# Where the epsilon of two layer norms is added: VectorE or GpSimd

**Trace summary.** The page is one execution under the profiler, slowest core; times in us unless marked ns, Lnnn a source line. Parts: engine busy times, 40 slices in busy tenths (PEclk is TensorE's granted clock), DMA queues, the critical chain, the costliest instruction groups (busy, mean ns, idle before and its releaser), DMA issues.

```text
span 706.6 us, 40604 instructions
## 1 busy us (share of the span) xinstructions
PE 625.1 (88%) x16453; PEld 477.2 (68%) x16453; DVE 591.3 (84%) x1763; ACT 504.7 (71%) x1132; POOL 513.4 (73%) x694
## 2 busy tenths in 40 slices
PE   3798999999999778657999999999999999999995
PEld 1577878878788756544666666666666666666665
DVE  3465696777978489947999999999999999999993
ACT  3565697788976345515888788888788888788874
POOL 5354476667655167724888888888888888888887
PEclk9999666667666578857999999999999999999998
DMA  6022212111110000000000000000000000000000
GB/s 180 25 73 70 70 46 61 44 40 45 46 39 16 4 1 1 0 1 1 10 10 10 8 14 7 7 7 7 10 12 7 7 7 7 13 10 7 9 10 14
DMA packets 22366, 16.97 MB, mean 24 GB/s; under 512 B 14377, under 2 KB 20010, under 8 KB 22314
## 3 DMA queue, kind: packets, MB, share of 16 engines
q1 hardware_dynamic: 22314, 16.27, 8.5%
HBM read 9.84 MB, written 3.21 MB: 18 GB/s over the span
## 4 chain that ended last, share of the span: by engine, by line
PE 36%; POOL 21%; issue 17%; DVE 15%; ACT 7%; POOLq 1%; DMA 1%; DVEq 1%; SPq 0%; ACTq 0%
POOL yc L487 10%; PE ps L917 9%; PE ps L904 9%; POOL acc L493 8%; DVE ln_n L326 4%; DVE hl L850 4%; PE ps L888 4%; ACT hh L614 2%; PE ps L869 2%; POOL xt L336 2%; ACT ye L622 2%; ACT xa L603 1%; DVE smax L302 1%; PE ps L1044 1%; PE ps L870 1%
## 5 line engine op out<-in xcount | busy, mean ns | idle before, releaser
L850 DVE SCALAR_TENSOR_TENSOR hl<-ps,hh 128x512 f16<-128x512 f32 (+1 forms) x400 | 259.6, 669 | 6.1 <-ACT hh L614 2.7
L614 ACT ACTIVATE hh<-ps 128x512 f16<-128x512 f32 (+1 forms) x400 | 233.1, 587 | 37.7 <-PE ps L1044 37.2
L1059 PEld LDWEIGHTS ps<-f_h,hh 128*128 128x128 f16 x1600 | 147.5, 98 | 75.6 <-DVE hl L850 38.2
L1059 PE MATMUL ps<-f_h,hh 128*128 128x64 f16 x1600 | 182.0, 193 | 17.5 <-DVE hl L850 17.4
L1060 PE MATMUL ps<-f_l,hh 128*128 128x64 f16 x1600 | 182.0, 193 | 0.0
L1061 PE MATMUL ps<-f_h,hl 128*128 128x64 f16 x1600 | 182.0, 193 | 0.0
L1060 PEld LDWEIGHTS ps<-f_l,hh 128*128 128x128 f16 x1600 | 143.9, 98 | 19.9
L487 POOL TENSOR_TENSOR yc<-ye,comb 128x256 f32<-128x256 f32 (+1 forms) x200 | 130.1, 650 | 29.3 <-ACT ye L622 11.4
L1043 PE MATMUL ps<-xa,w_h 128*128 128x512 f16 (+1 forms) x400 | 151.2, 378 | 0.0
L1044 PE MATMUL ps<-xb,w_l 128*128 128x512 f16 (+1 forms) x400 | 150.9, 377 | 0.0
L1061 PEld LDWEIGHTS ps<-f_h,hl 128*128 128x128 f16 x1600 | 144.2, 98 | 0.0
(11 more groups left out here) (154 smaller groups left out, 1426.8 us busy)
## 6 DMA issues: line engine op xcount, KB each, us to landing
xf<-in_x SPq DMA_DIRECT2D x24, 224.0 KB, 3.6
xv<-xs SPq DMA_DIRECT2D x28, 112.0 KB, 2.0
out_dram<-acc SPq DMA_DIRECT2D x24, 128.0 KB, 2.0
stage<-in_f SPq DMA_DIRECT2D x12, 128.0 KB, 3.2
xf<-in_x SPq DMA_DIRECT2D x8, 112.0 KB, 2.7
stage<-in_fb SPq DMA_DIRECT2D x4, 128.0 KB, 3.3
late_consts<-in_late SPq DMA_DIRECT2D x1, 357.0 KB
score_tables<-in_tables SPq DMA_DIRECT2D x1, 344.0 KB, 5.2
```

The costliest lines, as they stand in the source:

```text
L614: nc.scalar.activation(hh[e % 2][:, m, 0:n], z_src(e, m, n), ACT.Relu).then_inc(S["h_hi"], 1)
L850: nc.vector.scalar_tensor_tensor(hl[e % 2][:, m, 0:n], z_src(e, m, n), 0.0, hh[e % 2][:, m, 0:n], ALU.max, ALU.subtract).then_inc(S["h_lo" ...
L1059: nc.tensor.matmul(dst, hi, f2_h[:, f * NM + m, :], start=False, stop=False, skip_group_check=True)
```

**Starting point.**

| what | value |
|---|---|
| time, median of 3 runs | 708.18 us (706.58 to 710.77) |
| the profiled execution's own time | 708.51 us |
| its span in the trace | 706.6 us |
| busy over the span: PE, DVE, ACT, POOL | 625.1, 591.3, 504.7, 513.4 us |
| gram stage, 250 to 305 us: DVE, POOL busy | 50.61, 41.61 us of 55.00 |
| expert stage, 330 to 690 us: PE, DVE, ACT, POOL busy | 341.53, 352.43, 291.62, 315.45 us of 360.00 |
| chain that ended last: PE, POOL, issue, DVE, ACT | 36, 21, 17, 15, 7% |
| of it, GpSimd's two expert operations (yc L487, acc L493) | 10 and 8% of the span |

**Computes.**

```python
def _layernorm(x, axis=-1, eps=1e-05):
    m = jnp.mean(x, axis=axis, keepdims=True)
    v = jnp.var(x, axis=axis, keepdims=True)
    return (x - m) / jnp.sqrt(v + eps)
...
    h = _L0_tok_ref(x, ...)                      # window attention
    h = jnp.concatenate([cls_tok broadcast, h], axis=1)
    h = h + _L0_attn_ref(_layernorm(h), ...)     # linear attention
    h = h + _L0_ffn_ref(_layernorm(h), ...)      # 8 experts, top 2
    return h
```

**Patch.** The operation that adds epsilon leaves VectorE's queue, in both layer norms. GpSimd takes it in front of its power, as an addition of two tensors, for which a column tile `eps_col` is filled once at the start; GpSimd's power then waits for its own addition.

```diff
--- before.py
+++ after.py
@@ -73,6 +73,7 @@
         gw_sb, gb_sb, ww_sb, th_sb, ph_sb = gw_sb[0:C], gb_sb[0:C], ww_sb[0:C], th_sb[0:C], ph_sb[0:C]
         left_sb, right_sb, right_b = sb("left", [C + 1, 2 * P]), sb("right", [P, C]), sb("right_b", [1, C])
         half_neg = sb("half_neg", [P, NT])
+        eps_col = sb("eps_col", [P, NT])
         w1_h = sb("w1_h", [P, E * HID], F16)
         w1_l = sb("w1_l", [P, E * HID], F16)
         f2_h = sb("f2_h", [P, E * NM, C], F16)
@@ -310,12 +311,9 @@
                 ins = nc.vector.bn_aggr(ln_m[u][0:w, t, :], ln_s[u][0:w, t, :])
             ins.then_inc(S["lmean"], 1)
 
-        def ln_epsilon(dve, m, u, w, nt):
-
-            dve.wait_ge(S["lmean"], m)
-            nc.vector.tensor_scalar(ln_v[u][0:w, 0:nt], ln_m[u][0:w, 0:nt, 1], EPS, None, ALU.add).then_inc(S["lveps"], 1)
-
         def ln_rstd(pool, m, u, w, nt):
+            pool.wait_ge(S["lmean"], m)
+            nc.gpsimd.tensor_tensor(ln_v[u][0:w, 0:nt], ln_m[u][0:w, 0:nt, 1], eps_col[0:w, 0:nt], ALU.add).then_inc(S["lveps"], 1)
             pool.wait_ge(S["lveps"], m)
             nc.gpsimd.tensor_tensor(ln_r[u][0:w, 0:nt], ln_v[u][0:w, 0:nt], half_neg[0:w, 0:nt],
                                     ALU.pow).then_inc(S["lrstd"], 1)
@@ -408,7 +406,7 @@
 
         @block.gpsimd
         def _(pool):
-            fills = [(half_neg[:, :], -0.5),
+            fills = [(half_neg[:, :], -0.5), (eps_col[:, :], EPS),
                      (one_rows[:, :], 0.0), (x1t_t[:, B * TW:B * TW + P], 0.0)]
             fills += [(t[:, :, P:P + 2], 1.0) for t in xt] + [(t[C:P, :], 0.0) for t in xb]
             fills += [(t[r:r + 1, :], 1.0) for t in xb for r in (64, 96)] + [(one_rows[r:r + 1, :], 1.0) for r in (0, 32)]
@@ -737,14 +735,11 @@
                     dve.wait_ge(S["lnorm"], r - 1)
                 ln_moments(dve, r + 1, u, w, nt)
 
-            def epsilon1(r, u, w, nt):
-                ln_epsilon(dve, r + 1, u, w, nt)
-
             def normal1(r, u, w, nt):
                 if past(r, 2):
                     dve.wait_ge(S["llo"], r - 1)
                 ln_normalise(dve, kept_rows(r, w), r + 1, u, w, nt)
-            blocks_of(dve, [(moments1, 2), (stats1, 1), (epsilon1, 2), (normal1, 3)])
+            blocks_of(dve, [(moments1, 2), (stats1, 1), (normal1, 3)])
 
 
             dve.wait_ge(S["g_done"], G1 + 1)
@@ -786,9 +781,6 @@
             def moments(r, u, w, nt):
                 ln_moments(dve, r + (G1 + 2), u, w, nt)
 
-            def epsilon(r, u, w, nt):
-                ln_epsilon(dve, r + (G1 + 2), u, w, nt)
-
             def normal(r, u, w, nt):
                 dve.wait_ge(S["llo"], r + G1)
                 ln_normalise(dve, h2[u][0:w, 0:nt, :], r + (G1 + 2), u, w, nt)
@@ -849,7 +841,7 @@
                     dve.wait_ge(S["h_hi"], r * CH + (c + 1))
                     nc.vector.scalar_tensor_tensor(hl[e % 2][:, m, 0:n], z_src(e, m, n), 0.0, hh[e % 2][:, m, 0:n],
                                                    ALU.max, ALU.subtract).then_inc(S["h_lo"], 1)
-            expert_blocks(dve, [(MIXED, mixed), (STATS, stats), (MOMENTS, moments), (EPSILON, epsilon), (NORMAL, normal),
+            expert_blocks(dve, [(MIXED, mixed), (STATS, stats), (MOMENTS, moments), (NORMAL, normal),
                                 (GSCORES, gate_scores), (COMPARE, compare), (AHEAD, ahead), (COUNT, count), (SELECT, select),
                                 (TOTAL, total), (WEIGH, weigh)], chunk)
 
@@ -857,7 +849,7 @@
         @block.tensor
         def _(pe):
             pe.wait_ge(S["split"], 1)
-            pe.wait_ge(S["zeros"], 13)
+            pe.wait_ge(S["zeros"], 14)
 
             nc.tensor.matmul(bank(7)[:, 0:C], bias_v[:, :], w2_f, start=True, stop=True).then_inc(S["vb_done"], 1)
```

**Effect.** The kernel now needs 0.75% more time.

| | before | after |
|---|---|---|
| median of the runs | 708.79 us (706.58 to 710.77, 6 runs) | 715.54 us (712.82 to 716.74, 6 runs) |
| ratio, 95% interval | | 1.0075 (1.0045 to 1.0106) |
| span of the profiled execution | 706.6 us | 713.1 us |
| first power on GpSimd starts at | 251.4 us | 252.3 us |
| from there to the end of the span | 455.2 us | 460.8 us |

The kernel became slower. A round is the distance from one power to the next in the gram stage, a block the distance from the sum of expert 0 to the same sum of the next block; the means are over 19 rounds and ten blocks from the middle of each stage, where they repeat. The gram stage gained: from the first power to the first expert-0 sum it takes 327.55 - 252.34 = 75.21 us instead of 329.31 - 251.39 = 77.92.

A forecast was written before the change was run, and what follows sets the result against it. VectorE and GpSimd were both taken as full; the bound would move from VectorE to GpSimd at nearly the same period. Savings up to 7.4 and 4.8 us, taken back by GpSimd, summed to about zero: 708.5 us, range 702 to 715.

The forecast's parts named there:

- its relief, up to 7.4 us: Expert stage: VectorE, busy 352.43 of 360.00 us, loses one 0.31 us operation per block, worth up to 24 x 0.31 = 7.4 us.
- GpSimd's least time for a block: Expert stage: would go from 14.72 to about 15.05 us, against 15.08 today, taking back what VectorE gives up.
- about zero: Both stages: the bound moves from VectorE to GpSimd at nearly the same period, so the sum is about zero.
- The size of the addition: GpSimd, both stages: about 0.25 us at 4 elements; with a gap of 0.1 us, estimated at 0.3 to 0.35 us.
- The forecast of 2.11 us: Gram stage: GpSimd would need 0.65 + 0.11 + 1.02 + 0.33 = 2.11 us, as much as a round takes now.
- The way in which it was to end 7 us slower: Both stages: addition costs 0.5 us, GpSimd passes today's period by 0.15 us in 48 blocks and rounds; 715 us.

**Why the prediction was wrong on the cause, and where it was near.**

The main cause of the outcome, +0.75% (0.45 to 1.06%): in the expert stage GpSimd's new addition stands in a closed loop that sets the time of a block (one pass over 512 tokens through all 8 experts). The loop runs from the weighting of expert 3's output through GpSimd's queue (addition, power, five more experts' outputs, low part of the next layer norm), TensorE's transpose and the hidden units behind it, and ScalarE's copies of the transposed block to ScalarE's copy of expert 3's output, which stands behind them in its queue. The block went from 15.12 to 15.46 us, and the expert stage lost 8.2 us over 24 blocks; the gram stage gained 2.7 us. With the second norm's addition moved one chunk ahead, in front of the place where GpSimd waits for ScalarE, and nothing else changed, the block took 15.15 us and the kernel 0.9974 (0.9945 to 1.0003) of its time before.

- That VectorE, 98% busy, was a bound in the expert stage, so that its relief, up to 7.4 us, would pay for GpSimd's load: this step failed. With the addition taken from VectorE and given to nobody, the block stayed at 15.12 us, and VectorE waited 6.1 us for ScalarE where it had waited 0.7. The Trainium skill's Perfetto Trace Analysis (Identifying the Most-Contended Engine) has one find the busiest engine by occupancy and optimise it first; here the measurement decides otherwise, since relieving an engine with 352 of 360 us busy gave nothing in its stage.
- That GpSimd's least time for a block was 14.72 us and would grow to 15.05, under the 15.08 of before: this step failed as well, and it is the one that turned "about zero" into a loss. It took the 0.36 us that GpSimd waits in a block for spare time. The wait is for ScalarE's copy of expert 3's output, which itself follows GpSimd's own low part by way of TensorE: from the low part back to expert 3 it took 3.96 us before and 3.97 after. A wait inside the loop moves along with the loop, and so it was 0.36 us before and 0.35 after.
- The size of the addition was nearly right: 0.3 to 0.35 us with its gap was estimated, 0.28 us from start to start was measured. The loop's part in GpSimd's queue grew by 0.31 to 0.38 us (11.12 and 11.19 us by turns before, 11.50 after). The few hundredths beyond 0.28 were not taken apart.
- That the gram round, the period of one block of 512 tokens in the gram stage, would stay at 2.11 us, bound by GpSimd: wrong, it fell to 1.98 us and gave 2.7 us back. VectorE's operation was what that round paid for: with GpSimd loaded and VectorE not relieved it took 2.10 us, with VectorE relieved 1.98 us whether GpSimd had the addition or not. There the idle 0.33 us of GpSimd was indeed spare. The forecast of 2.11 us charged GpSimd 0.11 us between low part and power, which it no longer paid: the addition started as the low part ended. What bounds the round of 1.98 us wasn't tried.
- The forecast time, 708.5 us, was too low: by the ratio the kernel takes 708.2 x 1.0075 = 713.5 us, inside the stated 702 to 715 but beyond the 0.5% within which it was thought likeliest to stay. The way in which it was to end 7 us slower named the right engine, and its size, close to the 6.8 us between the medians, was luck: it rested on an addition of 0.5 us, which took 0.28, and on a loss in both stages, where one stage lost 8.2 us and the other gained 2.7.

**What to carry to other kernels.**

Before counting an idle time as spare, follow what the engine waits for back to its source: if it comes round to an earlier operation of the same queue, the wait belongs to a loop, and work added elsewhere in the loop lengthens every pass (here an addition of 0.28 us cost 0.34 us a block), while work put directly in front of that wait can be nearly free as long as it fits into it (here 0.03 us a block). A share of 98% busy isn't proof of a bound; taking the operation out, giving it to nobody, and looking at the period tests it. Where one change acts in two stages, give each stage its own sum: the same move gained 2.7 us in one and lost 8.2 us in the other.

**What the runs showed of the hardware.**

The 128 x 4 addition took 0.20 us on GpSimd (0.28 us from start to start), and on VectorE, where it added a constant and not a tensor, 0.15 to 0.44 us, 0.31 us at the median; GpSimd's power of the same shape took 1.02 us.
The window attention, which none of these kernels changes, ended at different times in the profiled executions: the first power on GpSimd started at 251.4, 252.3, 252.8, 250.3 and 255.6 us (before, after, epsilon left out, both engines adding, addition one chunk ahead). That is a spread of 5.3 us, nearly as much as the whole change moves (6.5 us of span), so the stages were compared from there on; where it comes from wasn't tried.
